# A pre-norm attention and ternary feed-forward layer on eight cores: query chunk stages over more steps, null keys in a pair's last step

### What does this kernel compute?

```python
# per core: x is (2048, 1024); 16 heads of 64, one shared key/value head, 2 null keys
xn = layernorm(x)
kv = xn @ Wkv;  k, v = kv[:, :64], kv[:, 64:]            # before the second norm
q  = (layer_norm(xn) * gamma) @ Wq                       # 1024 columns, 16 heads
k  = concat([null_k, k]);  v = concat([null_v, v])
q  = l2norm(q) * q_scale;  k = l2norm(k) * k_scale
sim = (q @ k.T) * 8.0                                    # causal; first 64 rows see all of the first 64 keys
out = softmax(masked sim) @ v @ Wout
W1t, W2t = ternary(W1), ternary(W2)                      # clip(round(W / (mean|W| + eps)), -1, 1)
y  = x + out + (relu(xn @ W1t.T + b1) @ W2t.T + b2)
```

### Which lines change?

- A query or key chunk is copied out of its bank by VectorE in the step after its last matmul (before, in the same step or one earlier); its square, column sum, logarithm, exponential and product stand in steps of their own up to 6 steps later (before, within 2 steps). VectorE multiplies every chunk; before, GpSimd multiplied those of blocks 1 to 3.
- The squares of key blocks 0 and 1, of block 0's queries and of block 1's first query chunk are on ScalarE, the others on GpSimd.
- The null keys' scores, before 12 separate stages of a matmul per pair, an exponential and values of their own, are now columns 256 to 383 of a pair's last step: 8 matmuls of 128 columns per pair beside that step's scores, one wider exponential, and values from the same tile.
- Column means of the query weights are copied to SBUF before they are subtracted.
- Small constants come packed in two f32 tensors and one bf16 tensor; query and key weights come from the host regrouped so that each partition's part of a group is contiguous in memory; the order of the first stages is changed.
- Block 3's loads of x for the output projection are issued 14 steps behind (before, 9); fewer weight jobs stand in the steps (106 against 120 of 128), the others behind them.

```diff
-NGROUP = [[(0, 2), (2, 4), (4, 6), (6, 8)], [(0, 2), (2, 4), (4, 6), (6, 8)], [(0, 2), (2, 4), (4, 8)], [(0, 8)]]
...
-        ("ln3", 0, 3), ("wga", 0), ("wga", 1), ("wgp", 0, 2), ("wga", 2), ("xt", 3), ("wga", 3), ("wgp", 0, 3),
-        ("s8",), ("nk",), ("k", 0, 0, 8), ("cm", 0), ("sq", ("k", 0)), ("cen", 0), ("ss", ("k", 0)), ("rs", ("k", 0)),
-        ("mul", ("k", 0)), ("q", 0, 0, 0, 8), ("sq", ("q", 0, 0)), ("cen", 1), ("v", 0, 0), ("v", 0, 1),
-        ("ss", ("q", 0, 0)), ("rs", ("q", 0, 0)), ("mul", ("q", 0, 0)), ("nulls",),
-        ("q", 0, 1, 0, 4), ("wgp", 1, 0), ("wgp", 1, 1), ("wgp", 1, 2), ("wgp", 1, 3), ("xld", 1)]
+        ("s8",), ("nk",), ("ln3", 0, 3), ("xt", 3), ("wga", 0), ("wga", 1), ("wgp", 0, 2), ("wga", 2), ("wga", 3),
+        ("wgp", 0, 3), ("k", 0, 0, 8), ("sq", ("k", 0)), ("cm", 0), ("cen", 0), ("ss", ("k", 0)), ("ln", ("k", 0)),
+        ("ex", ("k", 0)), ("q", 0, 0, 0, 8), ("sq", ("q", 0, 0)), ("mul", ("k", 0)), ("v", 0, 0), ("v", 0, 1),
+        ("ss", ("q", 0, 0)), ("ln", ("q", 0, 0)), ("ex", ("q", 0, 0)), ("cen", 1), ("mul", ("q", 0, 0)),
+        ("v", 0, 2), ("v", 0, 3), ("q", 0, 1, 0, 8), ("nulls",), ("vev", 0), ("qf", ("q", 0, 1)),
+        ("sq", ("q", 0, 1))]
+PREL += [("wgp", g, j) for g in (1, 2, 3) for j in range(4)] + [("xld", 1)]
...
+EARLY = [("k", 0), ("k", 1), ("q", 1, 0)] + [("q", 0, p) for p in range(NP)]
+
+DIRECT = [("k", 0), ("q", 0, 0)]
 
 
 def put_chunk(b, l, key, parts):
...
     for k in range(parts):
         put(b, l + k, *key, k * 8 // parts, (k + 1) * 8 // parts)
     l += parts
-    if key[1] > 0:
-        put(b, l - 1, "qf", key)
-        l += 1
-    put(b, l - 1, "sq", key)
-    put(b, l, "ss", key)
-    put(b, l, "rs", key)
-    put(b, l + 1, "mul", key)
+    put(b, l, "qf", key)
+    if key in EARLY:
+        put(b, l, "sq", key)
+        put(b, l + 2, "ss", key)
+        put(b, l + 2, "ln", key)
+        put(b, l + 3, "ex", key)
+        put(b, l + 4, "mul", key)
+    else:
+        put(b, l + 1, "sq", key)
+        put(b, l + 3, "ss", key)
+        put(b, l + 4, "ln", key)
+        put(b, l + 5, "ex", key)
+        put(b, l + 6, "mul", key)
...
-put_chunk(1, 0, ("q", 1, 1), 2)
-put_null(1, 4, 1, 0)
-for _p in range(2, NP):
-    put_chunk(1, 6 * _p - 7, ("q", 1, _p), 4)
-    if _p % 2 == 1:
-        put_null(1, 6 * _p - 1, 1, _p // 2)
...
-put_values(1, 41, 2)
-put_chunk(1, 44, ("k", 2), 4)
-put_chunk(1, 50, ("q", 2, 0), 4)
-put_chunk(1, 56, ("q", 2, 1), 4)
-put_null(2, 0, 2, 0)
+for _p in range(2, NP):
+    put_chunk(1, 6 * _p - 10, ("q", 1, _p), 4)
+put_chunk(1, 38, ("k", 2), 4)
+put_chunk(1, 44, ("q", 2, 0), 4)
+put_chunk(1, 50, ("q", 2, 1), 4)
+put_values(1, 55, 2)
 put_ln(2, 2, 3, 3)
-for _p in range(2, NP):
-    put_chunk(2, 6 * _p - 11, ("q", 2, _p), 4)
-put_null(2, 14, 2, 1)
-put_null(2, 38, 2, 2)
+put_chunk(1, 57, ("q", 2, 2), 4)
+for _p in range(3, NP):
+    put_chunk(2, 6 * _p - 18, ("q", 2, _p), 4)
 for _p in range(NP):
-    put_chunk(2, 37 + 6 * _p, ("q", 3, _p), 4)
-put(2, 85, "wold")
-put_chunk(2, 85, ("k", 3), 4)
-put_values(2, 91, 3)
-put_null(2, 94, 3, 0)
+    put_chunk(2, 30 + 6 * _p, ("q", 3, _p), 4)
+put(2, 77, "wold")
+put_chunk(2, 78, ("k", 3), 4)
+put_values(2, 86, 3)
...
-        put(3, _l + 9, "wx", _u + 4)
+        put(3, _l + 14, "wx", _u + 4)
...
-jobs(3, range(NP), (2, 4, 7, 10, 12))
+jobs(3, range(NP), (2, 5, 8, 11))
...
-            elif kind == "null":
-                b, g = s[1], s[2]
-                p0, p1 = NGROUP[b][g]
-                work_wait(pe, s)
-                pe.wait_ge(s_nkst, 2)
-                pe.wait_ge(s_qmul, NP * b + p1)
-                for p in range(p0, p1):
-                    mm = pe.matmul(bank(s)[0:32, :], nkst[:, 32 * p:32 * p + 32], QO[:, p, b * BW:(b + 1) * BW],
-                                   start=(p == p0), stop=(p == p1 - 1))
-                mm.then_inc(s_nsc, 1)
...
+            o = 0
+            if c == 4 * b + 3:
+
+                o = 128
+                if st == 3:
+                    pe.wait_ge(s_nkz, 1)
+                for qt in range(4):
+                    for hh in range(2):
+                        pe.matmul(ps[:, 2 * (st % 2) + hh, 0:128],
+                                  nkz[64 * hh:64 * hh + 64, qt * 128:(qt + 1) * 128],
+                                  QO[64 * hh:64 * hh + 64, p, b * BW + qt * 128:b * BW + (qt + 1) * 128],
+                                  start=(qt == 0), stop=(qt == 3))
             for hh in range(2):
-                mm = pe.matmul(ps[:, 2 * (st % 2) + hh, 0:512 - j0],
+                mm = pe.matmul(ps[:, 2 * (st % 2) + hh, o:o + 512 - j0],
...
-                        mm = pe.matmul(pav[:, hh, qt * 65:qt * 65 + 65], nexpT[:, n % 2, qt * 128:(qt + 1) * 128],
-                                       vn[:, 2 * p + hh, :], start=False, stop=True, skip_group_check=True)
+                        mm = pe.matmul(pav[:, hh, qt * 65:qt * 65 + 65], attnT[:, st % 6, hh, 256:384],
+                                       vn[:, qt, :], start=False, stop=True, skip_group_check=True)
...
-            elif kind == "mul" and (s[1] in SQA or s[1][0] == "k"):
+            elif kind == "mul":
                 key = s[1]
                 u = UIDX[key]
                 ve.wait_ge(s_urs, u + 1)
-                src = bank(key) if key in SQA else qf[:, SQP[key] % 2, :]
+                src = bank(key) if key in DIRECT else qf[:, QF[key] % 2, :]
...
-            elif kind == "nexp":
...
-            j0 = max(0, c - 4 * b) * 128
+            j0 = min(256, max(0, c - 4 * b) * 128)
...
-            elif kind == "mul" and s[1] in SQP and s[1][0] == "q":
-                b, p = s[1][1], s[1][2]
-                gp.wait_ge(s_urs, UIDX[s[1]] + 1)
-                gp.tensor_tensor(QO[:, p, b * BW:(b + 1) * BW], qf[:, SQP[s[1]] % 2, :], rs[:],
-                                 ALU.mult).then_inc(s_qmul, 1)
...
-        sy.dma_start(out=wkv32[:], in_=Wkvr).then_inc(s_wkvl, 16)
+        sy.dma_start(out=wkv32[:], in_=dWkv).then_inc(s_wkvl, 16)
         for g in range(4):
-            sy.dma_start(out=wq32[:, :, g * 256:g * 256 + 256],
-                         in_=Wqr[:, :, g * 256:g * 256 + 256]).then_inc(s_wq[g], 16)
+            sy.dma_start(out=wq32[:, :, g * 256:g * 256 + 256], in_=dWq[g]).then_inc(s_wq[g], 16)
```

More of the change, by code:

```diff
@@ L34, in make_consts @@
     return {
[L35 to L38, removed]
         "c_ident": np.eye(128).astype(ml_dtypes.bfloat16),
-    }
+        "c_od_mask": np.concatenate([np.full((128, 128), 1.0 / D), m0, m1], 1).astype(ml_dtypes.bfloat16),
+    }, blk
 STEPS = [(b, p, c) for b in range(NB) for p in range(NP) for c in range(4 * b + 4)]
@@ L64, in pair_end @@
     return b * NP + p if c == 4 * b + 3 else None
-NGROUP = [[(0, 2), (2, 4), (4, 6), (6, 8)], [(0, 2), (2, 4), (4, 6), (6, 8)], [(0, 2), (2, 4), (4, 8)], [(0, 8)]]
[L69 to L78, removed]
 PREL = [("ln1", 0, 0), ("ln2", 0, 0), ("ln1", 0, 1), ("ln2", 0, 1), ("ln3", 0, 0), ("xt", 0), ("ln1", 0, 2),
         ("ln2", 0, 2), ("ln3", 0, 1), ("xt", 1), ("ln1", 0, 3), ("ln2", 0, 3), ("ln3", 0, 2), ("xt", 2),
-        ("ln3", 0, 3), ("wga", 0), ("wga", 1), ("wgp", 0, 2), ("wga", 2), ("xt", 3), ("wga", 3), ("wgp", 0, 3),
[3 rows of a table removed]
-        ("q", 0, 1, 0, 4), ("wgp", 1, 0), ("wgp", 1, 1), ("wgp", 1, 2), ("wgp", 1, 3), ("xld", 1)]
+        ("s8",), ("nk",), ("ln3", 0, 3), ("xt", 3), ("wga", 0), ("wga", 1), ("wgp", 0, 2), ("wga", 2), ("wga", 3),
[5 rows of a table added]
+PREL += [("wgp", g, j) for g in (1, 2, 3) for j in range(4)] + [("xld", 1)]
 SCHED = [[] for _ in range(NS + LAG)]
+SLOT = {s: -1 for s in PREL}
 def put(b, l, *stage):
     SCHED[FIRST[b] + l].append(stage)
+    SLOT[stage] = FIRST[b] + l
+EARLY = [("k", 0), ("k", 1), ("q", 1, 0)] + [("q", 0, p) for p in range(NP)]
+DIRECT = [("k", 0), ("q", 0, 0)]
 def put_chunk(b, l, key, parts):
@@ L128, in put_ln @@
         put(b, l + 4 * d + 1 + d * k, "ln3", B, k)
[L131 to L139, removed]
-put(0, 2, "mul", ("q", 0, 1))
[L141 to L148, removed]
@@ new lines @@
+put(0, 1, "ex", ("q", 0, 1))
+put(0, 2, "mul", ("q", 0, 1))
+for _g, _l in ((1, -1), (2, 2), (3, 6)):
+    if _g == 1:
+        PREL += [("cm", 1), ("cmc", 1), ("cen", 2)]
+        put(0, 1, "cen", 3)
+    else:
+        put(0, _l, "cm", _g)
+        put(0, _l + 1, "cmc", _g)
+        put(0, _l + 2, "cen", 2 * _g)
+        put(0, _l + 4, "cen", 2 * _g + 1)
+for _p, _l in zip(range(2, NP), (0, 4, 8, 11, 14, 18)):
+    put_chunk(0, _l, ("q", 0, _p), 2)
+put_ln(0, 5, 1, 1)
+put(0, 15, "xld", 2)
+put_chunk(0, 21, ("k", 1), 2)
@@ L164 @@
+put_chunk(0, 24, ("q", 1, 0), 2)
+put_chunk(0, 28, ("q", 1, 1), 2)
+put_values(0, 30, 1)
 put_ln(1, 2, 2, 3)
 put(1, 28, "xld", 3)
-put_values(1, 41, 2)
-put_chunk(1, 44, ("k", 2), 4)
-put_chunk(1, 50, ("q", 2, 0), 4)
-put_chunk(1, 56, ("q", 2, 1), 4)
-put_null(2, 0, 2, 0)
+for _p in range(2, NP):
[4 more added lines that the diff above has]
+put_values(1, 55, 2)
 put_ln(2, 2, 3, 3)
```

(135 more changed lines are left out.)

118 lines of the change are left out of this document (42 added, 76 removed).

### Where does the old version spend its time?

How to read it: one execution, slowest core, us unless ns; L and a number is a source line. 1 busy time by engine, 2 the same in 40 slices (tenths; PEclk the granted TensorE clock), 3 DMA queues, 4 the chain that set the end, 5 groups by cost and what they waited for, 6 DMA issues and landing times.

```text
span 994.5 us, 17200 instructions; the slowest of 8 cores (977.5 to 994.5 us)
## 1 busy us (share of the span) xinstructions
PE 851.8 (86%) x5928; PEld 409.1 (41%) x5928; DVE 350.0 (35%) x452; ACT 454.3 (46%) x566; POOL 215.6 (22%) x224
## 2 busy tenths in 40 slices
PE   1676676777777778898888999999999999999998
PEld 1233332433333334454444444444444444444443
DVE  4464564456645665775666301000010000100000
ACT  2566565676777778897775330033102420034000
POOL 1553334432335342112111300100011001100000
PEclk9989778887889889999989999999999999999999
DMA  7843579556854369666769401110111002100101
GB/s 207 254 111 102 134 188 249 185 178 170 212 167 132 94 139 240 205 227 203 242 215 265 147 2 43 64 43 1 44 63 64 1 1 85 64 22 1 40 25 43
DMA packets 69650, 121.08 MB, mean 122 GB/s; under 512 B 34256, under 2 KB 39520, under 8 KB 69568
## 3 DMA queue, kind: packets, MB, share of 16 engines
q1 hardware_dynamic: 67168, 116.93, 39.4%
q0 software_dynamic: 1392, 2.90, 1.7%
q10 hardware_dynamic: 1008, 0.14, 0.1%
HBM read 100.10 MB, written 14.68 MB: 115 GB/s over the span
## 4 chain that ended last, share of the span: by engine, by line
PE 62%; DMA 13%; ACT 8%; issue 6%; POOL 5%; DVE 4%; SPq 2%; ACTq 0%; DVEq 0%; POOLq 0%
PE ps L697 22%; PE pw L721 11%; PE pav L721 11%; DMA ypart<-xw 8%; ACT attnT L983 6%; PE pw L599 5%; PE ps L640 3%; POOL sq L1045 3%; DMA wq<-Wq 2%; PE pav L661 2%; ACT rs L962 2%; PE pw L611 2%; DMA stg<-W2T 2%; PE pw L563 1%; SPq L1148 1%
## 5 line engine op out<-in xcount | busy, mean ns | idle before, releaser
L983 ACT ACTIVATE attnT<-ps,negC 128x1024 bf16<-128x1024 f32 (+1 forms) x320 | 299.5, 983 | 66.3 <-PE ps L640 64.8
L1012 ACT ACTIVATE h_sb<-ps,b_sb 128x512 bf16<-128x512 f32 x128 | 87.9, 687 | 303.3 <-PE ps L697 303.3
L697 PE MATMUL ps<-xnT,W1q 128*128 128x512 bf16 x1024 | 222.8, 380 | 0.0
L640 PE MATMUL ps<-QO,khsT 64*128 64x512 bf16 (+3 forms) x640 | 123.2, 381 | 37.0 <-ACT attnT L983 30.0
L697 PEld LDWEIGHTS ps<-xnT,W1q 128*128 128x128 fp8e4 x1024 | 100.5, 98 | 121.4 <-issue 1.4
L661 PEld LDWEIGHTS pav<-vones,attnT 128*128 128x128 bf16 x2176 | 106.5, 103 | 96.1 <-issue 58.6
L1067 POOL TENSOR_TENSOR attnT<-attnT,mask 128x256 bf16<-128x256 bf16 x128 | 94.8, 749 | 231.7 <-ACT attnT L983 229.7
L661 PE MATMUL pav<-vones,attnT 128*128 128x65 bf16 x2176 | 125.9, 201 | 20.4 <-DVE o_sb L887 14.3
L1076 POOL TENSOR_TENSOR stg<-stg,b_sb 128x1024 f32<-128x1024 f32 x16 | 37.4, 2343 | 375.5 <-DMA stg<-ypart 270.0
L908 DVE TENSOR_TENSOR stg<-pav,stg 128x512 f32<-128x512 f32 x16 | 11.1, 692 | 305.6 <-PE pav L721 305.6
L721 PE MATMUL pw<-W2q,h_sb 128*128 128x512 fp8e4 x512 | 112.1, 379 | 0.0
(11 more groups left out here) (99 smaller groups left out, 490.0 us busy)
## 6 DMA issues: line engine op xcount, KB each, us to landing
stg<-W1T SPq DMA_DIRECT2D x64, 512.0 KB, 5.7
stg<-W2T SPq DMA_DIRECT2D x64, 512.0 KB, 5.8
xr_sb<-x SPq DMA_DIRECT2D x16, 512.0 KB, 8.5
y<-stg SPq DMA_DIRECT2D x15, 512.0 KB, 2.9
xw<-x SPq DMA_DIRECT2D x24, 256.0 KB, 4.1
ypart<-xw SPq DMA_DIRECT2D x24, 256.0 KB, 5.4
stg<-ypart SPq DMA_DIRECT2D x12, 512.0 KB, 4.3
wq<-Wq SPq DMA_DIRECT2D x4, 1024.0 KB, 20.0
```

Source lines behind the costliest of these rows:

```text
L640: mm = pe.matmul(ps[:, 2 * (st % 2) + hh, 0:512 - j0], khsT[64 * hh:64 * hh + 64, c * 128:(c + 1) * 128], QO[64 * hh:64 * hh + 64, p, b * ...
L697: mm = pe.matmul(ps[:, k % 4, :], W1q[:, c, fc * 128:(fc + 1) * 128], xnT[:, c, g * BW:(g + 1) * BW], start=(c == 0), stop=(c == ND - 1))
L983: ac.activation(attnT[:, st % 6, :, j0:512], ps[:, 2 * (st % 2):2 * (st % 2) + 2, 0:512 - j0], AF.Exp, bias=negC[:, 0:1]).then_inc(s_exp, 1)
L1012: ac.activation(h_sb[:, fc, :], ps[:, k % 4, :], AF.Relu, bias=b1_sb[:, fc:fc + 1]).then_inc(s_h, 1)
```

### How fast was the old version?

| | |
|---|---|
| time, median of 3 runs | 995.75 us (991.01 to 1078.33) |
| profiled execution, its own time | 996.14 us |
| span of its slowest core (core 4), which the profile shows | 994.5 us |
| spans of all cores | 977.5 to 994.5 us |
| TensorE busy (matmul) | 851.8 us, 86% |
| ScalarE busy | 454.3 us, 46% |
| VectorE busy | 350.0 us, 35% |
| GpSimd busy | 215.6 us, 22% |

### Faster or slower?

The kernel now needs 8.2% less time.

The changed kernel takes 912.66 us (median of 4 runs, 909.69 to 1009.85), the kernel before beside it 993.74 us. The ratio is 0.9183, with a 95% interval of 0.9135 to 0.923: 8.2% faster, about 82 us (hereafter a hundredth of the ratio is taken as 10 us). The upper ends of these ranges are disturbed executions, which the ratio leaves out. The forecast of 955 us had the direction right and about half of the size, and its range ended at 922 us.

What follows compares the result with a forecast made beforehand. It took TensorE's in-order waits ahead of the feed-forward part as the bound. Terms: -43.6 - 12.3 - 7.2 + 24.1 + 14.5 - 8 = -32.5 us, some 8 us more for overlap: 955 us, range 922 to 985.

Steps and rivals of the forecast that it cites:

- 43.6 us of two waits: Blocks 0 to 3: TensorE's waits for GpSimd's square (31.6 us) and product ahead of null-key scores (12.0 us), both gone.
- 7.2 us at the start: Start: block 0's keys no longer behind the first weight group, 3.2 us; regrouped weights landing some 4 us sooner, a guess.
- 12.3 us of old null-key matmuls: Null keys: the separate score matmuls go, saving 12.3 us of TensorE.
- 8 us of clock: 120 to 280 us: a steadier TensorE is granted more than a clock of 0.83 or so, saving an estimated 8 us.
- 8 us of overlap: Null keys: the new small matmuls overlap by pairs of halves, saving some 8 us more.
- 24.1 us of new matmuls: Null keys: 256 small matmuls added, 24.1 us if each costs a weight load of 94 ns.
- what holds TensorE: About 45 to 380 us: no engine is full; in-order waits hold TensorE's queue, 31.6 us for squares, 12.0 us for products.
- a third of the waits would come back at ScalarE: Ahead of the feed-forward part: ScalarE, ending 30.0 us of TensorE's waits, comes next; 14.5 of 43.6 us come back.
- The way to the other side: VectorE's queue: 24 more products delay copies and evacuations, fourfold wait (+43 us), full null matmuls, about 1018 us; slower 0.07.

### Why the direction was right and the size wrong

**The main cause.** The kernel became about 82 us faster (8.2%, 993.74 to 912.66 us), because the stages of a query chunk and the scores of the null keys no longer stand where an in-order queue waits for the stage just before. With the stages put close together again and the null keys' scores in stages of their own, the changed kernel took 984.05 us (0.989 of the kernel before): undoing these two takes back about 70 of the 82 us. The steps alone undone gave back 42 us (958.53 us), the separate null scores alone 9 us (924.36 us); the other 19 us are theirs together, since separate null scores also wait for a product of the same step (22.7 us of TensorE's time with both undone, nothing in the changed kernel). The sizes are rough: with both undone block 0 took 77.8 us, 9 us more than in the kernel before, so the undone kernel has waits that the old one hadn't. What the new places of the query chunks are worth by themselves was not tested.

**The forecast's sum.** It came to 40.5 us: 36.3 us of waiting (43.6 us of two waits and 7.2 us at the start, less 14.5 us that come back) and 4.2 us of TensorE's busy time (12.3 us of old null-key matmuls, 8 us of clock and 8 us of overlap, less 24.1 us of new matmuls). TensorE's idle time fell by 56 us and its busy time by 25 us, so each half was some 20 us short.

**Right: what holds TensorE.** The forecast took TensorE's in-order waits in blocks 0 to 2 as the bound, and the trace bears it out: with the stages close together TensorE waits 36.4 us for GpSimd's square, with the steps 16.2 us. It took that wait as gone altogether, which it isn't: of the 43.6 us, the product's 12.0 us are gone and the square's 31.6 us became 16.2 us, with 3.3 us for ScalarE's squares new, so 24 us went.

**Wrong: a third of the waits would come back at ScalarE.** This step failed. Because 30.0 us of TensorE's waits ended on the exponential, the forecast gave 14.5 of the 43.6 us back and counted on a net 29.1 us. That wait did not grow, it fell to 23.0 us, and with it other waits that the forecast had not counted, so that TensorE's idle time fell by 41 us in blocks 0 to 2 though only 24 us of the two waits went. The exponentials had not been late because ScalarE was full: before, ScalarE itself stood 48.4 us in its queue waiting for TensorE's sums, and VectorE 50.7 us for TensorE's chunks. After the change these are 12.9 and 3.7 us, and with only the stages put close together again they are back at 46.7 and 36.4 us, with 35.0 us of TensorE waiting for exponentials. So these waits are, in the main, one short chain seen from three queues. The wait for the exponential doesn't go with the others in every run, though: with the null scores separate as well it was 23.3 us, while the wait for the square was 36.5 us. ScalarE's busy share of 60% to 73% in blocks 0 to 2 was no sign of a limit; it is 68% to 88% now, and the exponential is TensorE's largest wait behind the start, so ScalarE may yet be what comes next.

**Mis-sized: the clock.** This is the largest single miss. The forecast put 8 us on a better granted clock. TensorE's busy time ahead of the feed-forward part fell by 25 us, 390.9 to 366.2 us, for nearly the same work (the null keys' matmuls cover 12.8 us instead of 12.3 us); the same 248 matmuls of the query chunks took 416 ns each instead of 450 ns. In block 1 the mean granted clock rose from 0.83 to 0.96 as TensorE's idle time there fell from 32.3 of 111.8 us to 18.2 of 85.7 us; 79.5 us of busy time x 0.83 / 0.96 makes 68.7 us, and 68.6 us was measured. (For block 2 the same working makes 107 us, and 103.6 us was measured.)

These means mix stretches at 2.4 GHz with stretches at 1.2 GHz: on the slowest core of the changed kernel the granted clock is 1.00 from 280 to 284 us and 0.50 from 296 to 300 us. By the means of the slowest cores, 0.941 over 994.5 us and 0.970 over 910.6 us, the lower level, 0.50, held for 117 us before and for 55 us after. Half of the 62 us between them, times the busy share of 0.77 that blocks 0 to 3 had before, is an estimated 24 us. The Trainium skill, "TensorE: Matmul & The Clock Gate", section "What's actually happening", says that the gate passes half of the pulses unless the array has been busy of late; by that rule less waiting also makes the same matmuls shorter. Blocks 1 and 2 agree with it, but the amount of waiting alone doesn't give the clock: in block 0 the idle time halved, 21.8 to 11.0 us, and the clock stayed at 0.88, and with the stages put close together again block 2 idled 38.0 us, as before the change (37.4 us), at 0.93 against 0.87. Over all, 25 us of busy time went beside 56 us of idle time.

**Mis-sized: the null keys' matmuls.** The forecast charged 24.1 us, a weight load of 94 ns for each of 256, and took 8 us off for overlap. They cover 12.8 us, 50 ns each, and their weight loads 7.6 us, 30 ns each, as the two heads sit in different halves of the rows and their matmuls start two by two, 4 ns apart, a pair every 56 ns. The Trainium skill, "TensorE: Matmul & The Clock Gate", section "The mechanism", says that a weight load overlaps a running matmul only where the row groups differ. The trace agrees on the overlap, with 30 ns where one load takes 94 ns, but not on the "only": in the feed-forward part loads of all 128 rows, 98 ns each, start 2 ns behind a matmul of 128 rows that lasts 379 ns, and the matmuls keep their pace of one every 216 ns (medians).

**Half right: the start.** 7.2 us were forecast, 4 us of it a guess that the regrouped weights land sooner. By the medians over the cores they landed 5.0 us sooner, but block 0's first product came only 4.7 us sooner (37.5 to 32.8 us), the loads of x now ending the opening wait, and part of that was spent on more work ahead of the first exponential, which came 2.6 us sooner.

**Missed: block 3.** The forecast left it out; it gained 12 us, 150.6 to 138.4 us. With five weight jobs in a pair and the loads of x 9 steps behind, it took 152.1 us (two other parts undone as well, neither of which moved block 3 alone); with four jobs and 9 steps 140.7 us. The DMA queue waits 75 to 85 us for stores either way, but with five jobs VectorE waits 32.3 us for weights, against 9.6 us, and the evacuations behind it hold TensorE 11.9 us against 3.1 us. That the fifth job makes the difference is argued from these waits: five jobs were run only with the other two parts undone and 9 steps, not alone and not with 14.

**The way to the other side did not come.** The forecast feared that 24 more products on VectorE would lengthen TensorE's wait for its evacuations fourfold, by 43 us. (Its terms add up to about 1006 us with this, not to 1018 us.) The whole wait fell, 14.3 to 6.7 us, but that is block 3's doing, 13.8 to 3.1 us; in blocks 0 to 2, where the products stand, it rose from 0.5 to 3.6 us on the slowest cores, a small piece of what was feared. With the products back on GpSimd the time was the same (ratio 0.918 against 0.9183): with steps to spare it made no measured difference which engine multiplies.

**Still open.** With GpSimd's products block 2 took 130.0 us in the profiled execution, 6 us more than in the changed kernel, though the times of the two kernels can't be told apart; that execution took 920.44 us, against a median of 914.43 us. And the cause of the 16.2 us that TensorE still waits for squares is open; with the null scores in stages of their own that wait was 3.6 us, beside 14.7 us of waiting for products.

### What carries over to other kernels?

When several in-order engines pass one chunk around, a wait charged to a third engine can be the same short chain seen from another queue; look at what that engine's own queue waits for before giving part of the gain back to it. Put each stage of such a chain a step or two behind the stage that feeds it, and add the busy time that a steadier TensorE gets back through its granted clock, from rows at both levels; the amount of idle time alone doesn't give it. When an experiment undoes a part, compare its stretches with the kernel before too, to see whether it undid more than the change. And look for the queue that waits in order for stores: here a greater distance for the loads behind it was worth 2 us, and the run with more of them, which had other parts undone too, took 11 us longer.

### What did the hardware show that was not expected?

Matmuls of 64 rows and 128 columns, alternating between the two halves of the rows, start in pairs, one pair every 56 ns, and cover 50 ns each, the end of each group of eight included, where one load alone takes 94 ns. And the granted clock can pass through a stretch at the lower level inside an otherwise steady block, here on the slowest core (columns: stretch, busy us of PE, PEld, DVE, ACT and POOL with counts, granted clock, DMA share, GB/s):

```profile
270.00:284.00 14.00, 12.24 (x143) 6.71 (x141) 8.72 (x16) 12.91 (x16) 3.58 (x5) 1.00 0.57 156
284.00:316.00 32.00, 22.71 (x254) 12.71 (x252) 23.41 (x24) 23.97 (x27) 11.98 (x11) 0.74 0.92 206
```

In the second stretch TensorE idled 9.3 of 32 us, the DMA engines were 92% busy, and the mean granted clock fell from 1.00 to 0.74. In the feed-forward part it stayed at 1.00 for 460 us on all eight cores.
